# One token tile in five of the closing row additions moved from VectorE to GpSimd in a GNN and mixture-of-experts kernel

## The chip, the cores and the metric

One NeuronCore of a Trainium2 chip runs the whole program. The metric is the device time of one execution in microseconds (us). The engines are named PE (TensorE), DVE (VectorE), ACT (ScalarE), POOL (GpSimd) and SP (SyncE, which here only issues DMAs). Each runs its own list of instructions, and semaphores tie the lists together.

## What is computed

A graph layer over 3125 nodes of 256 features, then a mixture of eight experts of which each node (token) uses two:

```python
x = x + gnn(layernorm(x), W, edge_index)      # 3125 x 256, gather and segment sum over 53125 edges
tokens = layernorm(x)
probs = softmax(tokens @ router_w.T)
rw, re = top_k(probs, 2);  rw = rw / rw.sum(-1)
combine = zeros(N, 8);  combine[token, re] = rw
out = tokens
for e in range(8):
    h = gelu(tokens @ w1[e] + b1[e])
    out = out + combine[:, e] * (h @ w2[e] + b2[e])
return x + out
```

The last step per token is therefore a sum of three rows: the row `x + tokens`, and the two expert rows, each times its weight.

## The kernel before

The 3125 tokens lie in `NT` = 25 tiles of `P` = 128 partitions, with 256 fp32 values per partition. `X` holds all 25 tiles in SBUF. The 25 tiles are taken in `NB` = 5 chunks of `BT` = 5 tiles.

Up to 583 us the program computes the graph layer, routes the tokens, and runs the experts over 56 tiles of rows sorted by expert. In this expert loop DVE does two instructions a tile. L1238 (`second_hidden`) combines two tensors that lie in SBUF (`hidf` and `hid`) into the second fp16 part of the hidden rows; L1247 (`scale_rows`) reads a PSUM bank and one SBUF tensor. POOL sends each finished tile of expert rows back to a buffer in DRAM, `ybuf`, by an indirect DMA (L678), and behind the first 25 of these it does one `tensor_scalar` on a tile of `X` (L684), which adds the normalised row to the residual row.

The close comes after that, and the change lies in it. SP waits until all returned rows are in `ybuf`, and then issues five loads (L544), one a chunk, into `yplanes`, which lies in the big SBUF tensor that the profile calls `arena`: for each token its two expert rows, 128 partitions x 5 tiles x 512 fp32. Load c reports on `s_planes[c]`. DVE waits for a chunk's load and then does, per tile, two `scalar_tensor_tensor` instructions: L1266 is `X = yplanes[..., 0, :] * cw[..., 0] + X`, and L1268 is the same with the second expert row and weight. `cw` holds the two weights of each token, one scalar per partition. Both instructions have two tensors of SBUF as inputs. L1268 waits for L1266 of its tile by a semaphore (`link`), since it reads what that one wrote; the next tile's L1266 does not wait for it. L1268 counts up `s_fin`. SP waits for a chunk's five counts and issues its store from `X` to the output (L549); the last tile, which has 53 rows only, goes out in two small stores (L551, L552). The order of everything is written out by hand, and no scheduler moves it.

Of the kernel before, what the change touches and what calls it, by code (L numbers as in the profile page):

```python
# [19 lines left out]
ALU = mybir.AluOpType  # L20
# [6 lines left out]
def gnn_moe(nc, x, src, dst, W, router_w, w1, b1, w2, b2, out):  # L27
# [4 lines left out]
    NT = -(-N // P)  # L32
# [16 lines left out]
    BT = 5  # L49
    NB = NT // BT  # L50
# [13 lines left out]
    with ctx:  # L64
        def sb(name, shape, dt):
            return ctx.enter_context(nc.sbuf_tensor(name, shape, dt))

        def sem(name):
            return ctx.enter_context(nc.semaphore(name))


        X = sb("X", [P, NT, D], F32)
# [65 lines left out]
        yplanes = arena[:, 0:2 * NT * 2 * D].bitcast(F32).rearrange("p (t k d) -> p t k d", k=2, d=D)  # L138
# [95 lines left out]
        cw = moe(P, [NT, 2], F32)  # L234
# [121 lines left out]
        s_xup = sem("residual_rows_added")  # L356
# [21 lines left out]
        s_idx2 = sem("return_rows_known")  # L378
        s_planes = [sem(f"expert_rows_loaded_{c}") for c in range(NB)]
        s_fin = sem("outputs_ready")  # L380
        s_out = sem("outputs_written")

        block = ctx.enter_context(nc.Block())
# [16 lines left out]

        XUP = float(1 << 11)
        LAG = 2
        TABS = 13
        EXPO1 = float(127 + 15 + 126)
        HI = (range(0), range(0, 4), range(4, 8), range(8, 12), range(12, 2 * NE))
# [40 lines left out]
        def chunk_at(t):  # L446

            return ((t - SHIFT) // BT, (t - SHIFT) % BT) if t >= SHIFT else None
# [9 lines left out]
        def _(sp):  # L458
# [37 lines left out]
            def load_expert(e):  # L496
                for o, dram in enumerate((w1, w2)):
                    sp.dma_start(wf[:, bass.ds(e, 1), o, :].rearrange("p a (k c) -> p (a k) c", k=KD),
                                 dram[bass.ds(e, 1), :, :].rearrange("a (k p) c -> p (a k) c", p=P)).then_inc(s_ew, 16)

            load_expert(0)
            with sp.Fori(1, NE) as e:
                load_expert(e)
            sp.wait_ge(s_tabs, TABS)
            sp.dma_start(b2rep[:].rearrange("p e d -> p (e d)"),
# [37 lines left out]
            for c in range(NB):  # L543
                sp.dma_start(yplanes[:, c * BT:(c + 1) * BT, :, :], planes[:, c * BT:(c + 1) * BT, :, :]).then_inc(s_planes[c], 16)  # L544
            for c in range(NB):
                sp.wait_ge(s_fin, (c + 1) * BT)
                n = BT if c < NB - 1 else BT - 1
                t = c * BT
                sp.dma_start(out[t * P:(t + n) * P, :].rearrange("(t p) c -> p t c", p=P),  # L549
                             X[:, t:t + n, :]).then_inc(s_out, 16)  # L550
# [6 lines left out]
        def _(pool):  # L557
# [57 lines left out]
            with pool.Fori(0, NT // 5) as i:  # L615
                for q in range(5):
                    t = i * 5 + q
# [22 lines left out]
            def count_up(tile, pattern, mult, base=0):  # L640
                table(pool.iota(tile, pattern=pattern, base=base, channel_multiplier=mult,
                                allow_small_or_imprecise_dtypes=True))
# [15 lines left out]
            count_up(elist[:], [[0, MT], [1, NE]], 0)  # L658
            assert k[0] == TABS


            for c in range(NB):
# [3 lines left out]
                for q in range(BT):  # L666
                    for w in range(2):
                        t = c * BT + q
# [5 lines left out]
            for j in range(MT):  # L674
                if j % GT == 0:
                    pool.wait_ge(s_idx2, j // GT + 1)
                pool.wait_ge(s_yd, j + 1)
                pool.indirect_dma_start(ybuf, bass.IndirectOffsetOnAxis(idxI[:, j:j + 1], 0),  # L678
                                        ysb[:, j % YR, :], None, bounds_check=2 * NP - 1,
                                        oob_is_err=False).then_inc(s_ret[j % YR], 16)  # L680
                if j == 0:
                    pool.wait_ge(s_xlo, NT)
                if j < NT:
                    pool.tensor_scalar(X[:, j, :], X[:, j, :], xgain[:, j:j + 1], xshift[:, j:j + 1],  # L684
                                       ALU.mult, ALU.add).then_inc(s_xup, 1)


        @block.scalar
# [129 lines left out]
        def _(dve):  # L818
# [4 lines left out]
            def link(ins):  # L823

                count[0] += 1
                ins.then_inc(s_v, 1)
                dve.wait_ge(s_v, count[0])
# [105 lines left out]
            def layernorm_second(R):  # L933

                dve.wait_ge(s_stat, R * NT)
                me, mo, ve, vo = (stats[:, :, c] for c in (1, 4, 2, 5))
                dve.tensor_tensor(lt1[:], me, mo, ALU.add)
                link(dve.tensor_tensor(lt2[:], me, mo, ALU.subtract))
                dve.tensor_scalar(mean[:], lt1[:], 0.5, None, ALU.mult)
                dve.tensor_tensor(rstd[:], ve, vo, ALU.add)  # L940
                link(dve.scalar_tensor_tensor(lt3[:], lt2[:], 0.25, lt2[:], ALU.mult, ALU.mult))
                link(dve.scalar_tensor_tensor(lt2[:], rstd[:], 1.0 / D, lt3[:], ALU.mult, ALU.add))
                dve.tensor_scalar(lt1[:], lt2[:], EPS, None, ALU.add).then_inc(s_var, 1)
                layernorm_root(1)
# [40 lines left out]
            with dve.Fori(0, R) as r:  # L985
# [56 lines left out]
                for t in range(NT, NT + SHIFT):  # L1042
                    ab, c = chunk_at(t)
# [9 lines left out]
            layernorm_second(R)  # L1053
            dve.wait_ge(s_tabs, TABS)
            wide8 = lambda a: a.unsqueeze(2).to_broadcast([P, BT, NE])
# [172 lines left out]
            def read_notes(g):  # L1228
                at = slice(g * GT, (g + 1) * GT)
                dve.wait_ge(s_inf[g], 16 * GT)  # L1230
                link(dve.tensor_tensor(samef[:, at], infos[:, at, 1], ej[:, at], ALU.is_equal))
                link(dve.tensor_scalar(otherI[:, at], samef[:, at], -1.0, 1.0, ALU.mult, ALU.add))
                link(dve.tensor_tensor(idxI[:, at], infos[:, at, 0].bitcast(I32), otherI[:, at], ALU.add))
                dve.tensor_tensor(idxI[:, at], idxI[:, at], badI[:, at], ALU.bitwise_or).then_inc(s_idx2, 1)
# [6 lines left out]
            def scale_rows(j):  # L1241
                dve.wait_ge(s_y, j + 1)
                if j >= YR:
                    dve.wait_ge(s_ret[j % YR], 16 * (j // YR))
                if j % GT == 0:
                    chosen[0] = expert_values(mybir.EngineType.DVE, ejI, j // GT, NE - 1)
                dve.scalar_tensor_tensor(ysb[:, j % YR, :], bank[3 + j % 4][:, 0:D], yd[:, j:j + 1],  # L1247
                                         b2rep[:, bass.ds(chosen[0][j % GT], 1), :].rearrange("p o d -> p (o d)"),
                                         ALU.mult, ALU.add).then_inc(s_yd, 1)

            chosen = [None]
            dve.wait_ge(s_b2, 16)
            for j in range(MT + LAG):
                if j < MT:
                    second_hidden(j)
                    if j % GT == 0:
                        read_notes(j // GT)
                if j >= LAG:
                    scale_rows(j - LAG)

            for c in range(NB):
                dve.wait_ge(s_planes[c], 16)
                for q in range(BT):
                    t = c * BT + q
                    dve.wait_ge(s_xup, t + 1)
                    link(dve.scalar_tensor_tensor(X[:, t, :], yplanes[:, t, 0, :], cw[:, t, 0:1], X[:, t, :],  # L1266
                                                  ALU.mult, ALU.add))
                    dve.scalar_tensor_tensor(X[:, t, :], yplanes[:, t, 1, :], cw[:, t, 1:2], X[:, t, :],  # L1268
                                             ALU.mult, ALU.add).then_inc(s_fin, 1)
# [3 lines left out]
        def _(pe):  # L1273
# [123 lines left out]
            pe.wait_ge(s_round_end, 1)  # L1397
            pe.wait_ge(s_tabs, TABS)

# [52 lines left out]
            def hidden(j):  # L1452
                if j % GT == 0:
                    for u, value in enumerate(expert_values(mybir.EngineType.PE, ejI, j // GT, NE - 1)):
                        expert[j + u] = value
                pe.wait_ge(s_xt[j % XR], 16 * (j // XR + 1))
                if j >= HB:
                    pe.wait_ge(s_gelu, 2 * (j - HB + 1))
                for f in range(KD):
                    for k in range(KD):  # L1460
                        for a, (sw, sx) in enumerate(PARTS):
                            last = mm(bank[j % HB][:, f * P:(f + 1) * P],  # L1462
                                      wparts[:, bass.ds(expert[j], 1), 0, sw, k * D + f * P:k * D + (f + 1) * P].rearrange("p e w -> p (e w)"),
                                      xts[:, j % XR, sx * KD + k, :],
                                      start=(k == 0 and a == 0), stop=(k == KD - 1 and a == 2))
                last.then_inc(s_hid, 1)
# [11 lines left out]

            for j in range(MT + LAG):
                if j < MT:  # L1480
                    hidden(j)
                if j >= LAG:
                    outputs(j - LAG)

# [21 lines left out]
```

## Time and profile before

| | |
|---|---|
| median of three runs | 624.76 us (623.68 to 625.62) |
| the profiled execution: its time, and its span | 623.85 us, 621.9 us |
| DVE busy over the span | 419.8 us (68%) |
| PE busy | 393.1 us (63%) |
| ACT busy | 247.2 us (40%) |
| POOL busy | 173.0 us (28%) |
| DMA queue of SP and ACT | 48.33 MB, 33.8% of 16 engines' span |

The span runs from the first instruction of the program to the last; the time holds some 2 us more that lie around it. "Busy" counts an engine's own instructions and not its waits. Shares over the whole span say little about the close, which is only the last 35 us of it, so the rows below are of that stretch, and of the expert loop, where DVE and POOL last work beside each other.

### The profile page before, as it was taken

What the parts mean: (1) busy time and instruction counts of PE and PEld (TensorE: products, weight loads), DVE (VectorE), ACT (ScalarE), POOL (GpSimd) and SP (SyncE); (2) the same over time, 40 slices, a digit from 0 to 9 for tenths busy, and PEclk for the clock granted to TensorE, in tenths of its full rate; (3) what the DMA queues carried; (4) which work ended last, traced back from release to release, by engine and by line L of the source; (5) the groups of instructions that cost most, each with busy time, mean ns of one, the idle gap of its engine ahead of it and who ended that gap; (6) DMA issues with size and microseconds to landing.
All of it is one profiled execution on the core that took longest, in us unless ns stands there. A gap on an engine that the chain in (4) does not pass through costs nothing.

```text
span 621.9 us, 12691 instructions
## 1 busy us (share of the span) xinstructions
PE 393.1 (63%) x3866; PEld 334.9 (54%) x3866; DVE 419.8 (68%) x1029; ACT 247.2 (40%) x626; POOL 173.0 (28%) x213
## 2 busy tenths in 40 slices
PE   3000498983689999999999552403003989999500
PEld 2000398763579999999988542403003767777300
DVE  4999721659978998899657981551995455555377
ACT  0870000973755555555400422222303667677300
POOL 3310210565000000000000105415371688755500
PEclk9999955995669999999999655555556899999855
DMA  6100000001966645845790202102143568767296
GB/s 219 64 9 0 17 11 2 1 1 35 201 118 152 107 108 109 159 108 108 131 299 3 86 0 86 61 26 86 43 168 64 116 130 147 145 138 131 59 385 234
DMA packets 141510, 63.26 MB, mean 102 GB/s; under 512 B 122426, under 2 KB 134400, under 8 KB 141324
## 3 DMA queue, kind: packets, MB, share of 16 engines
q1 hardware_dynamic: 131660, 48.33, 33.8%
q0 software_dynamic: 5760, 14.14, 7.2%
q10 hardware_dynamic: 4032, 0.03, 0.4%
q8 instruction: 34, 0.56, 0.4%
q14 instruction: 24, 0.20, 0.1%
HBM read 16.99 MB, written 18.76 MB: 57 GB/s over the span
## 4 chain that ended last, share of the span: by engine, by line
PE 49%; DVE 23%; issue 9%; DMA 6%; POOL 4%; SPq 4%; ACT 3%; DVEq 1%; POOLq 0%; ACTq 0%
PE bank L1349 22%; PE bank L1462 7%; PE bank L1474 6%; PE bank L1319 5%; PE bank L1367 4%; DVE arena L891 4%; POOL dispatched_rows L669 4%; PE bank L1335 3%; DMA arena<-arena 3%; SPq L528 3%; DVE X L1266 2%; DVE X L1268 2%; DMA dispatched_rows<-arena 2%; DVE emax L1134 1%; PE bank L1325 1%
## 5 line engine op out<-in xcount | busy, mean ns | idle before, releaser
L1349 PE MATMUL bank<-arena 128*128 128x256 f16 x1250 | 149.9, 274 | 1.6 <-DMA arena<-arena 1.6
L1349 PEld LDWEIGHTS bank<-arena 128*128 128x128 f16 x1250 | 118.6, 98 | 14.9 <-issue 1.8
L742 ACT ACTIVATE arena<-bank 128x400 f16<-128x400 f32 x200 | 88.2, 507 | 82.6 <-PE bank L1367 77.5
L1462 PE MATMUL bank<-arena 128*128 128x128 f16 x672 | 62.1, 229 | 28.2 <-DMA arena<-dispatched_rows 25.2
L1023 DVE SCALAR_TENSOR_TENSOR X<-bank,rsdown,X 128x256 f32<-128x256 f32 x125 | 58.0, 480 | 30.9 <-PE bank L1349 30.7
L1462 PEld LDWEIGHTS bank<-arena 128*128 x672 | 49.2, 99 | 41.0 <-issue 31.1
L669 POOL DMA_INDIRECT dispatched_rows<-arena x50 | 49.6, 992 | 74.2 <-DVE arena L1121 48.4
L678 POOL DMA_INDIRECT expert_rows<-arena x56 | 57.4, 1026 | 43.7 <-DVE arena L1247 33.6
L1367 PE MATMUL bank<-second,arena 128*128 128x100 f16 x800 | 58.4, 225 | 16.0 <-DVE second L1014 11.0
L1367 PEld LDWEIGHTS bank<-second,arena 128*128 128x128 f16 x800 | 50.6, 107 | 21.2 <-ACT arena L742 10.1
L1014 DVE TENSOR_TENSOR arena<-iotah,second 128x2048 f16<-128x2048 f16 x50 | 60.9, 1217 | 1.5 <-PE bank L1367 1.4
L1238 DVE SCALAR_TENSOR_TENSOR arena<-arena 128x256 f16<-128x256 f32 x56 | 27.3, 487 | 46.7 <-ACT arena L807 45.5
L802 ACT ACTIVATE arena<-bank,arena 128x128 f32<-128x128 f32 x112 | 45.2, 453 | 29.5 <-PE bank L1462 26.3
L631 POOL MEMSET done<- 1x1 f32 x1 | 0.1, 89 | 190.3 <-DVE X L1023 190.3
L1474 PE MATMUL bank<-arena 128*128 x336 | 47.8, 278 | 3.4 <-DVE arena L1238 2.9
L1014 DVE TENSOR_TENSOR second<-keytab,second 128x1600 f16<-128x1600 f16 x50 | 49.3, 985 | 0.0
L1474 PEld LDWEIGHTS bank<-arena 128*128 128x128 f16 x336 | 28.1, 98 | 14.9 <-issue 5.1
L1423 PE MATMUL bank<-arena 128*128 128x40 f16 x5 | 1.1, 215 | 52.1 <-DVE arena L1100 52.1
L891 DVE TENSOR_SCALAR arena<-second,iotaf 128x416 f16 x128 | 30.5, 325 | 0.2 <-issue 0.2
L610 POOL DMA_INDIRECT wrows<-edge_table,startI x14 | 16.5, 1182 | 45.9 <-DVE startI L907 38.9
L807 ACT ACTIVATE arena<-arena 128x256 f16<-128x256 f32 x56 | 28.5, 508 | 1.8
L620 POOL TENSOR_TENSOR X<-X,second 128x256 f32 x25 | 18.2, 727 | 39.1 <-ACT second L733 38.8
(276 smaller groups left out, 566.7 us busy)
## 6 DMA issues: line engine op xcount, KB each, us to landing
arena<-expert_rows SPq DMA_DIRECT2D x5, 1280.0 KB, 12.0
second<-in_L_ffn_w SPq DMA_DIRECT2D x16, 256.0 KB, 3.8
X<-in_x SPq DMA_DIRECT2D x4, 768.0 KB
out<-X SPq DMA_DIRECT2D x4, 640.0 KB
dispatched_rows<-arena SPq DMA_DIRECT2D x9, 130.0 KB
arena<-in_L_ffn_b SPq DMA_DIRECT2D x1, 1024.0 KB, 5.0
arena<-dispatched_rows SPq DMA_TRANSPOSE x56
expert_rows<-arena POOLq DMA_INDIRECT x56
```

Source lines behind the costliest of these rows:

```text
L669: pool.indirect_dma_start(xs, bass.IndirectOffsetOnAxis(posI[:, t, w:w + 1], 0), rows16[:, c % 2, q, :].bitcast(I32), None, bounds_check=N ...
L678: pool.indirect_dma_start(ybuf, bass.IndirectOffsetOnAxis(idxI[:, j:j + 1], 0), ysb[:, j % YR, :], None, bounds_check=2 * NP - 1, oob_is_e ...
L742: act.activation(CNT[:, t % 2, :].rearrange("p (a d) -> p a d", a=NT)[:, :, g * SD:(g + 1) * SD], bank[g % CB][:, 0:NT * SD].rearrange("p ...
L802: act.activation(hidf[:, j % 2, f * P:(f + 1) * P], bank[j % HB][:, f * P:(f + 1) * P], ACT.Gelu, bias=b1t[:, f, j:j + 1], scale=tab[:, 0, ...
L891: dve.tensor_scalar(lowhot[:, bass.ds(j, 1), :].rearrange("p o c -> p (o c)"), lowh[:], iotaf[:, bass.ds(j, 1)], None, ALU.is_equal).then_ ...
L1014: last = dve.tensor_tensor(hot[:, s, :, :].rearrange("p w (c b) -> p w c b", b=2), table.rearrange("p (c b) -> p c b", b=2).unsqueeze(1).t ...
L1023: dve.scalar_tensor_tensor(X[:, a, :], half_slot(n), rsdown[:, a:a + 1], X[:, a, :], ALU.mult, ALU.add).then_inc(s_aa, 1)
L1319: mm(bank[7][:, 0:NT], lowhot[:, :, c], highhot[:, :, c], start=False, stop=False)
L1349: last = mm(half_slot(n), AT[:, d % (2 * BT), c * BT + q, :], H[:, s, d, :], start=(j == 0 and s == 0), stop=(j == BT - 1 and s == 1))
L1367: last = mm(bank[g % CB][:, 0:NT * SD].rearrange("p (a d) -> p a d", a=NT)[:, :, w * GROUP:(w + 1) * GROUP], hotlow[:, g // SPS, g % SPS * ...
L1462: last = mm(bank[j % HB][:, f * P:(f + 1) * P], wparts[:, bass.ds(expert[j], 1), 0, sw, k * D + f * P:k * D + (f + 1) * P].rearrange("p e ...
L1474: last = mm(bank[3 + j % 4][:, 0:D], hid[:, j % HB, sh, k * P:(k + 1) * P], wparts[:, bass.ds(expert[j], 1), 1, sw, k * D:(k + 1) * D].rea ...
```

## The change

In each chunk the first tile (`POOLED` = 0) is left out by DVE and done by POOL. POOL has no instruction here that scales and adds at once, so it does four: two `tensor_scalar` that multiply the two expert rows by their weights in place, and two `tensor_tensor` that add them to `X`, one after the other. The two additions each wait for what they read on a new semaphore, `s_pfin`. SP waits for four counts of `s_fin` and four of `s_pfin` per chunk before it issues the chunk's store.

```diff
             for c in range(NB):
-                sp.wait_ge(s_fin, (c + 1) * BT)
+                sp.wait_ge(s_fin, (c + 1) * (BT - 1))
+                sp.wait_ge(s_pfin, (c + 1) * 4)
                 n = BT if c < NB - 1 else BT - 1
...
+            pool.wait_ge(s_xup, NT)
+            for c in range(NB):
+                pool.wait_ge(s_planes[c], 16)
+                t = c * BT + POOLED
+                for w in range(2):
+                    pool.tensor_scalar(yplanes[:, t, w, :], yplanes[:, t, w, :], cw[:, t, w:w + 1], None,
+                                       ALU.mult).then_inc(s_pfin, 1)
+                for w in range(2):
+                    pool.wait_ge(s_pfin, c * 4 + 2 + w)
+                    pool.tensor_tensor(X[:, t, :], X[:, t, :], yplanes[:, t, w, :], ALU.add).then_inc(s_pfin, 1)
...
                 for q in range(BT):
                     t = c * BT + q
+                    if q == POOLED:
+                        continue
                     dve.wait_ge(s_xup, t + 1)
```

On POOL the program ended, before the change, with the last groups of returned rows (L678):

```order
L678 DMA expert_rows<-arena 6400x256 [waits expert_outputs_scaled,return_rows_known]
L678 DMA expert_rows<-arena 6400x256 [waits expert_outputs_scaled] x7
L64 UNCONDITIONAL_BRANCH
```

The same place after the change, where L681 is the line that was L678, and L695 and L699 are the new scalings and additions (the first two chunks of five are shown):

```order
L681 DMA expert_rows<-arena 6400x256 [waits expert_outputs_scaled,return_rows_known]
L681 DMA expert_rows<-arena 6400x256 [waits expert_outputs_scaled] x7
L695 TENSOR_SCALAR arena<-arena 128x256 [waits expert_rows_loaded_0,residual_rows_added]
L695 TENSOR_SCALAR arena<-arena 128x256
L699 TENSOR_TENSOR X<-X,arena 128x256 [waits outputs_ready_on_gpsimd] x2
L695 TENSOR_SCALAR arena<-arena 128x256 [waits expert_rows_loaded_1]
L695 TENSOR_SCALAR arena<-arena 128x256
L699 TENSOR_TENSOR X<-X,arena 128x256 [waits outputs_ready_on_gpsimd] x2
```

Nothing ahead of these instructions moved on POOL; its new work stands wholly behind the last returned row.

On SP the close before the change, from the first of the five loads on:

```order
L544 DMA arena<-expert_rows 128x5x512 x4
L549 DMA out<-X 128x5x256 [waits outputs_ready] x4
L549 DMA out<-X 128x4x256 [waits outputs_ready]
L551 DMA out<-X 48x256
L552 DMA out<-X 5x256
```

And after it:

```order
L546 DMA arena<-expert_rows 128x5x512 x4
L552 DMA out<-X 128x5x256 [waits outputs_ready_on_gpsimd,outputs_ready] x4
L552 DMA out<-X 128x4x256 [waits outputs_ready_on_gpsimd,outputs_ready]
L554 DMA out<-X 48x256
L555 DMA out<-X 5x256
```

The loads and stores keep their order and sizes; each store of a chunk has one wait more. On DVE, the pairs of L1266 and L1268 are 20 after the change where they were 25.

## Rows read from the trace of the kernel before

**Rows 1.** Chain that ended last, 583 to 622 us: start, duration, what.

```profile
by line: DVE X L1266 27.2%; DVE X L1268 26.5%; DMA arena<-expert_rows 15.6%; issue 9.3%; DMA expert_rows<-arena 5.4%; POOLq L64 3.2%; POOL expert_rows L678 1.3%; DVE arena L1247 1.3%; POOLq L678 0.1%; SPq L541 0.1%
...
586.61 2.10 DMA expert_rows<-arena
588.77 6.10 DMA arena<-expert_rows
594.89 0.50 DVE X L1266
```

**Rows 2.** Timeline of the close: start, duration, engine, line, operation, out<-in, [idle before <-releaser].

```profile
594.89 0.48 DVE L1266 SCALAR_TENSOR_TENSOR X<-arena,X 128x256 f32<-128x256 f32 x1 [10.38 <-DMA arena<-expert_rows]
595.41 0.49 DVE L1268 SCALAR_TENSOR_TENSOR X<-arena,X 128x256 f32<-128x256 f32 x1
595.81 0.48 DVE L1266 SCALAR_TENSOR_TENSOR X<-arena,X 128x256 f32<-128x256 f32 x1
...
617.41 0.48 DVE L1268 SCALAR_TENSOR_TENSOR X<-arena,X 128x256 f32<-128x256 f32 x1
617.92 0.37 SPq L549 DMA_DIRECT2D out<-X  x1
...
618.88 0.91 SPq L552 DMA_DIRECT2D out<-X  x1
```

**Rows 3.** What SP's queue waited for, 583 to 622 us: total, times, longest.

```profile
SPq L549 <- DVE X L1268: 19.9, 5, 4.2
```

**Rows 4.** The five loads, line L544: duration ns min/median/max, first and last start; landing.

```profile
L544 SPq DMA_DIRECT2D arena<-expert_rows x5: 387/520/3482, 588.8 to 593.0; - x5
...
DMA to landing us min/median/max: 6.1/12.0/15.2
```

**Rows 5.** Stretches: length, PE, PEld, DVE, ACT, POOL busy, PE clock, DMA share, GB/s.

```profile
605.00:610.00 5.00, 0.00 (x0) 0.00 (x0) 4.82 (x12) 0.00 (x0) 0.00 (x0) 0.50 1.06 395
610.00:615.00 5.00, 0.00 (x0) 0.00 (x0) 4.79 (x12) 0.00 (x0) 0.00 (x0) 0.50 0.71 249
```

**Rows 6.** POOL's operations on one tile, by line: duration ns min/median/max.

```profile
L684 POOL TENSOR_SCALAR X<-X,arena x25: 552/562/842, 484.9 to 534.2; 128x256 f32<-128x256 f32 x25
```

**Rows 7.** POOL's additions in the graph layer, by line: duration ns min/median/max.

```profile
L620 POOL TENSOR_TENSOR X<-X,second x25: 722/727/731, 109.9 to 137.7; 128x256 f32 x25
```

**Rows 8.** Timeline of the expert loop, DVE L1238 beside POOL L684, three places.

```profile
486.60 0.48 DVE L1238 SCALAR_TENSOR_TENSOR arena<-arena 128x256 f16<-128x256 f32 x1 [2.58 <-ACT arena L807]
486.68 0.83 POOL L684 TENSOR_SCALAR X<-X,arena 128x256 f32<-128x256 f32 x1
...
491.81 0.48 DVE L1238 SCALAR_TENSOR_TENSOR arena<-arena 128x256 f16<-128x256 f32 x1 [0.35 <-ACT arena L807]
492.00 0.72 POOL L684 TENSOR_SCALAR X<-X,arena 128x256 f32<-128x256 f32 x1
...
496.00 0.55 POOL L684 TENSOR_SCALAR X<-X,arena 128x256 f32<-128x256 f32 x1
```

**Rows 9.** The same timeline, four places at which L684 started first.

```profile
513.16 0.55 POOL L684 TENSOR_SCALAR X<-X,arena 128x256 f32<-128x256 f32 x1
...
513.60 0.47 DVE L1238 SCALAR_TENSOR_TENSOR arena<-arena 128x256 f16<-128x256 f32 x1
...
516.79 0.56 POOL L684 TENSOR_SCALAR X<-X,arena 128x256 f32<-128x256 f32 x1
517.09 0.54 DVE L1238 SCALAR_TENSOR_TENSOR arena<-arena 128x256 f16<-128x256 f32 x1 [0.85 <-ACT arena L807]
...
520.36 0.55 POOL L684 TENSOR_SCALAR X<-X,arena 128x256 f32<-128x256 f32 x1
520.63 0.57 DVE L1238 SCALAR_TENSOR_TENSOR arena<-arena 128x256 f16<-128x256 f32 x1 [0.82 <-ACT arena L807]
...
530.18 0.84 POOL L684 TENSOR_SCALAR X<-X,arena 128x256 f32<-128x256 f32 x1
530.20 0.48 DVE L1238 SCALAR_TENSOR_TENSOR arena<-arena 128x256 f16<-128x256 f32 x1 [0.41 <-ACT arena L807]
```

**Rows 10.** Durations of L1238, by line: ns min/median/max.

```profile
L1238 DVE SCALAR_TENSOR_TENSOR arena<-arena x56: 469/485/568, 478.9 to 582.4; 128x256 f16<-128x256 f32 x56
```

More of the change, by code:

```diff
@@ L380, in gnn_moe @@
         s_fin = sem("outputs_ready")
+        s_pfin = sem("outputs_ready_on_gpsimd")
         s_out = sem("outputs_written")
@@ L402, in gnn_moe @@
         LAG = 2
+        POOLED = 0
         TABS = 13
```

## The prediction, made before the changed kernel was run

> **What bounds the close now.** I read the chain of waits first, cut to the last 39 us, because the change touches nothing earlier. It runs from the last returned row through the first load to DVE, and from there through DVE alone: its two lines take 27.2% and 26.5% of that stretch [rows 1]. The timeline shows how tight that is. From the first L1266 at 594.89 to the end of the last L1268 at 617.89, 25 tiles take 23.0 us, 0.92 us each. L1268 starts 0.52 us after L1266 of its tile, since it waits for its result; the next L1266 starts only 0.40 us after that L1268, while it still runs [rows 2]. SP's queue confirms it from the other side: the five stores wait 19.9 us for L1268 [rows 3]. Behind DVE's end lie 0.03 us to the store's issue and then 4.0 us to the end of the span at 621.9.
>
> Next I asked what lies just under DVE. The five loads are issued from 588.8 to 593.0, and land 6.1 (first), 12.0 and 15.2 us (longest) after their issue [rows 4]. The last one is thus there at about 608.2, and the five come some 3.3 us apart, (608.2 - 594.9) / 4. DVE needs 4.6 us a chunk now, so it waits for the first load only. The DMA engines are full from 605 to 610 and 0.71 busy from 610 to 615 [rows 5]: about 3 us before DVE's end they have slack.
>
> **What the change removes.** Five of 25 tiles leave DVE: 5 x 0.92 = 4.60 us. A chunk would then take 3.68 us, still more than the 3.3 us between loads, so the loads don't eat the saving; the last chunk would start at 594.89 + 4 x 3.68 = 609.6, behind the landing at 608.2. The stores keep up too: at the 395 GB/s of the full stretch one of 0.66 MB takes 1.7 us, and they come every 3.7.
>
> **What it adds.** POOL gets 10 `tensor_scalar` and 10 `tensor_tensor` of 128x256 fp32. The first kind takes 0.552 us undisturbed (L684), the second 0.727 (L620) [rows 6, 7]. A chunk is 2 x 0.552 + 2 x 0.727 = 2.56 us, against 3.68 for DVE's four tiles, and POOL has nothing else left to do. By the durations alone POOL is hidden. SP's extra wait is long met when DVE is the later one; I give it 0.03 us, the size of the step from DVE's end to the store's issue [rows 2].
>
> **What the two do to each other** is the term that decides. In the expert loop L684 meets L1238, a DVE instruction with two SBUF tensors as inputs, the form of L1266 and L1268. Where L1238 started 0.08 us earlier, L684 took 0.83 us; where 0.19 us earlier, 0.72; alone, 0.55 [rows 8]. In both pairs the added time ends at the same moment of L1238: 0.28 - (-0.08) gives 0.36 us after its start, and 0.17 + 0.19 gives 0.36 too. So POOL is held off until DVE is 0.36 us into its 0.48. The other way round: where L1238 started 0.30 and 0.27 us into an L684 it took 0.54 and 0.57 us instead of its median 0.485; where 0.44 us into one, 0.47 [rows 9, 10]. Again a common moment, 0.30 + 0.055 and 0.27 + 0.085, about 0.355 us after L684's start. Each holds the other off, in full, for about 0.36 us. The Trainium skill states this ("SBUF — State Buffer", section "Who interferes with whom"): a DVE instruction with two SBUF inputs and a GpSimd instruction that reads SBUF exclude one another. It says the loser blocks for the whole instruction; the rows say 0.36 of 0.48 and of 0.55 us, and I sum by the rows.
>
> For the `tensor_tensor` the trace before shows no such meeting. I take 0.355 plus all of its additional duration, 0.355 + 0.175 = 0.53 us; the bounds are 0.355 (it holds no longer than a scaling) and 0.727 (its whole duration).
>
> Now DVE's stream. It holds 0.36 of each 0.52 and 0.40 us, so the free gap is 0.16 us behind L1266 and 0.04 us behind L1268. A POOL instruction that stands waiting gets in when DVE lets go, and pushes DVE's next by its hold minus the gap: a scaling by 0.195 or 0.315, an addition by 0.37 or 0.49. POOL's next instruction is ready 0.55 to 0.8 us after it got in, and one DVE instruction has gone by in between (0.355 + 0.36 = 0.715, or 0.53 + 0.36 = 0.89), so it takes the next gap, of the other kind. A chunk's four cost 0.195 + 0.315 + 0.37 + 0.49 = 1.37 us, all five 6.85 us. None of it falls into idle time of DVE, since DVE is then always behind the loads, and POOL's work on a chunk, 2.56 us plus at most 4 x 0.36 us of waiting, is 4.0 us, below DVE's 3.68 + 1.37 = 5.05.
>
> **The sum.** -4.60 + 6.85 + 0.03 = +2.3 us. DVE would end near 620.2 instead of 617.9, and the profiled time of 623.85 becomes 626.1. That execution lies 0.9 us below the median of the runs, 624.76, so against that I forecast **627.0 us**, +0.36%. In another form: 20 POOL instructions may cost DVE 4.57 / 20 = 0.23 us each before the change loses; I expect 0.34.
>
> Bounds of the term: if an addition holds 0.355 us like a scaling, the five chunks cost 5 x 1.02 = 5.1, a sum of +0.5. If it holds 0.727, 5 x (0.51 + 0.57 + 0.69) = 8.85, a sum of +4.3. If POOL only ever gets in at the wider gap (0.04 us may be too short to change hands in), 5 x (2 x 0.195 + 2 x 0.37) = 5.65, a sum of +1.1; both mild cases together give 5 x 4 x 0.195 = 3.9, a sum of -0.7.
>
> **Rivals.**
> *The two do not disturb each other in the close.* Then the sum is -4.6 us: 620.2. For it: in one pair L1238 began 0.02 us after L684 and still ran in its 0.48 us, so DVE does not always lose [rows 9]. Against it: in that pair POOL lost instead, 0.84 us, so something was still exclusive. If DVE always won, POOL could use only gaps of 0.16 and 0.04 us, too short for a hold of 0.355, and would starve until DVE runs out of work. This case decides for faster as soon as an average POOL instruction costs DVE under 0.23 us.
> *DVE wins ties often, and POOL falls behind.* POOL would then be late in the last chunk. Its 2.56 us of the last chunk can start at 608.2, DVE without delays ends at 613.3, so there are 2.5 us to spare; only if POOL lags by over a chunk does it end last. The sum lies between -4.6 and +1, near 623.5.
> *Exclusion over whole instructions*, as the page's words have it, with the durations of the rows. DVE's hold of 0.48 us then leaves a gap of 0.04 behind L1266 and -0.08 behind L1268, the pair's L1268 coming in fully behind a POOL instruction; the four cost 0.51 + 0.63 + 0.69 + 0.81 = 2.64 us, five chunks 13.2, a sum of +8.6: 633.4. Against it stands the L1238 that began 0.44 us into an L684 of 0.55 us and lost nothing [rows 9].
>
> **Chances.** A measurement of this kernel tells about 0.3% (1.9 us) from no change. I give 0.62 to the mutual holds as summed, with sums from +1.1 to +4.3; about 0.42 of that is above +1.9. The milder versions, -1.9 to +1.1, get 0.20. Little or no disturbance, with a gain over 1.9 us, gets 0.13. Above +4.3, the whole-instruction case included, 0.05, all slower. So faster 0.13, same 0.20 + 0.20 = 0.40, slower 0.42 + 0.05 = 0.47. The range leaves out the undisturbed case and the worst one: 623.3 to 629.3 us, from -1.5 to +4.5. For the likeliest case alone it is 625.9 to 629.1.
>
> **What would show it.** Everything up to the first landing unchanged, near 594.9. DVE's L1282 and L1284 (the two lines after the change) with medians above 0.48 us, many at 0.7 to 1.0, and their sum of added time near 6.9 us. POOL's scalings at 0.55 to 0.9 and additions at 0.73 to 1.1, ending near 612, well before DVE. DVE's chunks at some 5 us while POOL works, and 3.7 where it does not. The last store issued near 620.2 and released by DVE. I am wrong if DVE's instructions keep 0.48 us (no mutual hold), if the additions hold DVE for less than 0.4 us, or if the last store is released by POOL.

## The result and the profile after

The changed kernel is slower by a little: median 625.49 us over 22 runs against 624.22 us for the kernel before over its 22, a ratio of 1.0020 with a 95% interval of 1.0011 to 1.0029. That is +1.3 us (0.7 to 1.8), where +2.3 was forecast. The profiled execution took 625.94 us, its span was 624.0.

Of that execution's 2.1 us more span, 1.1 lie ahead of the close: the first load landed at 596.0 instead of 594.9, in a part of the program that the change does not touch (in the trace of a later run, whose program is the one before up to that point, it landed at 596.8). The rest is the close. This is its timeline, first where it starts, then over one period of the new pattern, DVE and POOL apart (start, duration, engine, line, operation; L1282 and L1284 are the lines that were L1266 and L1268):

```profile
596.00 0.48 DVE L1282 SCALAR_TENSOR_TENSOR X<-arena,X 128x256 f32<-128x256 f32 x1 [10.34 <-DMA arena<-expert_rows]
596.14 2.14 POOL L695 TENSOR_SCALAR arena<-arena 128x256 f32<-128x256 f32 x2 [7.41 <-DMA arena<-expert_rows]
596.52 0.58 DVE L1284 SCALAR_TENSOR_TENSOR X<-arena,X 128x256 f32<-128x256 f32 x1
```

```profile
599.30 0.94 DVE L1282 SCALAR_TENSOR_TENSOR X<-arena,X 128x256 f32<-128x256 f32 x1
600.27 0.58 DVE L1284 SCALAR_TENSOR_TENSOR X<-arena,X 128x256 f32<-128x256 f32 x1
600.78 0.47 DVE L1282 SCALAR_TENSOR_TENSOR X<-arena,X 128x256 f32<-128x256 f32 x1
601.29 0.58 DVE L1284 SCALAR_TENSOR_TENSOR X<-arena,X 128x256 f32<-128x256 f32 x1
601.79 0.47 DVE L1282 SCALAR_TENSOR_TENSOR X<-arena,X 128x256 f32<-128x256 f32 x1
602.30 0.83 DVE L1284 SCALAR_TENSOR_TENSOR X<-arena,X 128x256 f32<-128x256 f32 x1
603.05 0.94 DVE L1282 SCALAR_TENSOR_TENSOR X<-arena,X 128x256 f32<-128x256 f32 x1
```

```profile
599.94 2.10 POOL L695 TENSOR_SCALAR arena<-arena 128x256 f32<-128x256 f32 x2
602.13 1.58 POOL L699 TENSOR_TENSOR X<-X,arena 128x256 f32<-128x256 f32 x2
```

No DVE instruction of the close lasted over 0.49 us before [rows 2]. Now, against POOL's four instructions, DVE does six in 3.75 us, which took 2.75 before (three times 0.92). Four of the six are longer: 0.94 and 0.83 beside the additions (+0.46 and +0.35), 0.58 twice beside the scalings (+0.10 each). POOL waits for DVE too: its two scalings take 2.10 us here and 1.83 where nobody is beside them (the run in turns, below).

The lines of the four operations (duration ns min/median/max, first and last start), and what SP's queue waited for:

```profile
L695 POOL TENSOR_SCALAR arena<-arena x10: 1004/1062/1145, 596.1 to 612.3; 128x256 f32<-128x256 f32 x10
```

```profile
L699 POOL TENSOR_TENSOR X<-X,arena x10: 722/753/784, 598.4 to 614.2; 128x256 f32<-128x256 f32 x10
```

```profile
L1282 DVE SCALAR_TENSOR_TENSOR X<-arena,X x20: 471/475/940, 596.0 to 618.4; 128x256 f32<-128x256 f32 x20
```

```profile
L1284 DVE SCALAR_TENSOR_TENSOR X<-arena,X x20: 484/581/831, 596.5 to 619.0; 128x256 f32<-128x256 f32 x20
```

```profile
SPq L552 <- DVE X L1284: 13.6, 5, 4.5
...
SPq L549 <- POOL X L699: 6.3, 4, 2.5
```

DVE's stretch, from 596.0 to 619.44, is 23.44 us for 40 instructions. It was 23.01 for 50. Without disturbance 40 would take 18.42 (23.01 less five times 0.917), so POOL's 20 instructions cost DVE 5.0 us. Four times SP also waits for POOL (L549), but each store goes out behind a wait for DVE (L552), the last one too. So far this is +0.4 us.

The other half microsecond stands behind DVE. The span ended 4.03 us after DVE's last instruction before, and 4.53 after the change. The instructions at the close of the program (L64, which each engine runs when its list is done) show who was late. Of the kernel before, and then of the changed one:

```profile
L64 POOLq DRAIN  x1: 11266/11266/11266, 585.1 to 585.1; - x1
...
L64 SPq DRAIN  x1: 7/7/7, 621.7 to 621.7; - x1
L64 SPq EVENT_SEMAPHORE  x1: 17/17/17, 621.9 to 621.9; - x1
```

```profile
L64 POOLq DRAIN  x1: 9574/9574/9574, 614.2 to 614.2; - x1
...
L64 SPq DRAIN  x1: 7/7/7, 623.2 to 623.2; - x1
L64 SPq EVENT_SEMAPHORE  x1: 17/17/17, 623.9 to 623.9; - x1
```

Each engine closes with a DRAIN, and the last EVENT_SEMAPHORE of each comes only when all drains are through, at 621.9 before and 623.9 after. Before, POOL's last DMA ended at 587.58, and its drain at 585.1 + 11.3 = 596.3, 8.7 us later, long before SP's at 621.7. In the changed kernel POOL's last addition ended at 614.97 and its drain at 614.15 + 9.57 = 623.73, again 8.76 us later, and now 0.5 us after SP's at 623.23. The program ended with POOL's drain. The row of before was in the trace, and the prediction did not use it: it called POOL hidden.

### The profile page after: what moved, and what is told of

Read it like the earlier page. It is cut to its first block, busy times and chain, and to the rows that moved or that the text cites. A ratio compares the mean times of both kernels' runs of the same rounds, so it can differ in the third digit from the quotient of the medians.

```text
span 624.0 us, 12707 instructions
## 1 busy us (share of the span) xinstructions
PE 395.1 (63%) x3866; PEld 334.6 (54%) x3866; DVE 421.2 (68%) x1019; ACT 247.4 (40%) x626; POOL 188.8 (30%) x233
## 4 chain that ended last, share of the span: by engine, by line
PE 48%; DVE 23%; issue 9%; DMA 7%; POOL 5%; SPq 4%; ACT 3%; DVEq 0%; ACTq 0%; POOLq 0%
PE bank L1365 22%; PE bank L1478 6%; PE bank L1490 6%; PE bank L1335 5%; PE bank L1383 4%; DVE arena L905 4%; POOL dispatched_rows L672 4%; DMA arena<-arena 3%; SPq L530 2%; PE bank L1351 2%; DVE X L1282 2%; DVE X L1284 2%; DMA dispatched_rows<-arena 2%; DVE emax L1148 1%; DVE arena L1141 1%
## 5 line engine op out<-in xcount | busy, mean ns | idle before, releaser
L681 POOL DMA_INDIRECT expert_rows<-arena x56 | 56.6, 1012 | 44.7 <-DVE arena L1261 33.3
```

## The experiments

All stretches below are DVE's closing instructions, from the start of the first to the end of the last. Undisturbed, 20 pairs take 18.42 us. The runs of which a stretch is given and no ratio were measured once.

**The additions alone.**

```diff
-                for w in range(2):
-                    pool.tensor_scalar(yplanes[:, t, w, :], yplanes[:, t, w, :], cw[:, t, w:w + 1], None,
-                                       ALU.mult).then_inc(s_pfin, 1)
```

> The changed kernel with GpSimd's two scalings a chunk left out (tile 0 of each chunk is summed without its weights); its two additions stay. Theory A, mutual exclusion by the reads: each addition holds VectorE for 0.35 to 0.49 us, as seen in the changed kernel, so VectorE's 40 instructions take 18.4 + 10 x 0.42 = 22.6 us from the first to the end of the last, with about ten of them at 0.83 to 0.97 us and the rest at 0.48. Theory B, a slow-down by anything else that GpSimd's presence brings (semaphores, a shared memory rate): all instructions beside GpSimd are a little longer, and the stretch is near 18.4 + 2.5. If the additions hold like a scaling was forecast to (0.355 us), each costs 0.11 to 0.23, and the stretch is 20.1.

Measured: 22.65 us. Ten additions thus cost 4.2, 0.42 each, as theory A had it; the other instructions stayed at 0.48.

```profile
L1281 DVE SCALAR_TENSOR_TENSOR X<-arena,X x20: 485/485/973, 596.0 to 617.6; 128x256 f32<-128x256 f32 x20
```

At least half of L1281's instructions are at their usual 485 ns, and the longest at 973: the cost falls on single instructions and does not spread over all, as theory B wanted. POOL was done 7.6 us before DVE here, and the end came 4.02 us behind DVE, as before the change.

**The scalings alone.**

```diff
-                for w in range(2):
-                    pool.wait_ge(s_pfin, c * 4 + 2 + w)
-                    pool.tensor_tensor(X[:, t, :], X[:, t, :], yplanes[:, t, w, :], ALU.add).then_inc(s_pfin, 1)
```

> The changed kernel with GpSimd's two additions a chunk left out (tile 0 of each chunk is stored without its expert rows); its two scalings stay. As read from the changed kernel's trace: each scaling lets two VectorE instructions through and costs VectorE 0.10 us, so the 40 instructions take 18.4 + 1.0 = 19.4 us, and a scaling lasts 1.0 to 1.15. By the forecast's hold of 0.355 us from a scaling's start: 0.195 or 0.315 each, 20.9 us, and a scaling lasts 0.55 to 0.91.

Measured: 19.88 us, so ten scalings cost 1.5, 0.15 each: between the two figures. A scaling that fell in the wide gap (behind L1279, the pair's first) cost 0.10, one in the narrow gap 0.22 (instructions of 0.70 us). Ten lasted 0.92 to 1.21 us.

```profile
L695 POOL TENSOR_SCALAR arena<-arena x10: 922/1142/1214, 595.4 to 610.0; 128x256 f32<-128x256 f32 x10
```

**Nobody does the tile.** Tile 0 of each chunk goes out without its expert rows, and POOL has no closing work.

> Nobody does tile 0 of each chunk (its rows are stored without the expert rows): VectorE's saving alone, GpSimd idle. All theories: 20 tiles x 0.92 = 18.4 us from first to last, no instruction over 0.49 us, 4.6 us faster than before, ratio 0.9927. GpSimd's last drain ends with the stores, 4.0 us after VectorE's last; in the changed kernel it ended 4.5 us after. If that half microsecond belongs to VectorE's shorter list or to the stores and not to GpSimd's work, it is here too, and the gain is 4.1.

Measured: ratio 0.9921 (0.9907 to 0.9934), 4.9 us faster; stretch 18.65 us, 0.2 of it a wait for the second load. The end came 4.05 us after DVE. So the term for what is removed was right, and the extra half microsecond comes with POOL's work.

**In turns.**

```diff
+                dve.wait_ge(s_pfin, (c + 1) * 4)      # DVE, ahead of a chunk
...
+                if c:
+                    pool.wait_ge(s_fin, c * (BT - 1))  # POOL, ahead of a chunk
```

> Same work as the changed kernel, but VectorE waits for GpSimd's tile before it starts a chunk, and GpSimd for VectorE's four: never both at once. Exclusion theory: each scaling 0.55 us, each addition 0.73, each VectorE instruction 0.48; five times (2.65 + 3.7) is about 32 us in all. Rival: this scaling (one scalar, in place, other tensor) is itself a 1.0 us instruction whoever runs beside it; then it lasts 1.0 here too. The drain of GpSimd at the end: 0.5 us late again if GpSimd's arithmetic late in the program causes it.

Measured: one run of 641.33 us, from POOL's first to DVE's last instruction 37 us, and the durations of both when nobody is beside them:

```profile
L697 POOL TENSOR_SCALAR arena<-arena x10: 911/922/925, 597.2 to 627.9; 128x256 f32<-128x256 f32 x10
```

```profile
L1287 DVE SCALAR_TENSOR_TENSOR X<-arena,X x20: 484/485/486, 601.3 to 633.8; 128x256 f32<-128x256 f32 x20
```

Here both were wrong in part. The scaling alone is neither 0.55 us nor 1.0: it takes 0.92, while L684, a multiplication and an addition over the same shape, takes 0.55 [rows 6]. The row that I had priced it with was of another form. The additions took 0.72 as L620 had said, and of the 5 us by which the whole exceeded the expected 32, ten scalings at 0.37 more make 3.7. POOL's drain ended 1.1 us behind SP's, and the end came 5.15 us behind DVE.

**One SBUF input for DVE.** Its two closing instructions add to a PSUM bank, not to `X`, so its rows come out as other numbers (the first of the two lines is shown).

```diff
-                    link(dve.scalar_tensor_tensor(X[:, t, :], yplanes[:, t, 0, :], cw[:, t, 0:1], X[:, t, :],
+                    link(dve.scalar_tensor_tensor(X[:, t, :], yplanes[:, t, 0, :], cw[:, t, 0:1], bank[3][:, 0:D],
```

> The changed kernel, but VectorE's two closing instructions add to a PSUM bank in place of X (so its four tiles of a chunk come out as other numbers): one SBUF tensor as input each, where they had two. GpSimd's work is the same. Theory A (they exclude each other over the second SBUF read): no VectorE instruction is held, all last what they last alone, and GpSimd's scalings take 0.55 and its additions 0.73 us. Theory B (any work of both at once is slower, or DMA writes into the same memory are the cause): the same lengthening as in the changed kernel, VectorE instructions of 0.58 to 0.94 us and scalings of 1.0.

```profile
L1282 DVE SCALAR_TENSOR_TENSOR X<-arena,bank x20: 474/476/481, 595.9 to 613.2; 128x256 f32<-128x256 f32 x20
```

```profile
L695 POOL TENSOR_SCALAR arena<-arena x10: 910/922/925, 596.1 to 610.8; 128x256 f32<-128x256 f32 x10
```

```profile
L699 POOL TENSOR_TENSOR X<-X,arena x10: 721/722/726, 598.0 to 612.6; 128x256 f32<-128x256 f32 x10
```

```profile
L64 POOLq DRAIN  x1: 9517/9517/9517, 612.5 to 612.5; - x1
...
L64 SPq DRAIN  x1: 7/7/7, 618.0 to 618.0; - x1
```

This settles what the two disturb each other over. With the second SBUF input gone, all 40 DVE instructions keep 0.48 us, and POOL's take what they take alone, though both engines work through the same stretch and the same DMAs run. (The 0.55 us that I expected for the scaling is the same mistake as before; this run and the one in turns agree on 0.92.) DVE's stretch was 18.26 us. And yet the run took 624.18 us: the span ended 8 us after DVE, at 622.3, because POOL's last addition ended at 613.3 and its drain at 622.05. From DVE's first closing instruction (595.94) to the end are 26.35 us, where it was 27.04. Even with no disturbance at all, the change would have gained some 0.7 us of the 4.6.

**Interleaved order, no POOL.** The kernel before, with the next tile's first addition ahead of this tile's second:

```diff
-                for q in range(BT):
+                first = count[0]
+                for q in range(BT + 1):
                     t = c * BT + q
-                    dve.wait_ge(s_xup, t + 1)
-                    link(dve.scalar_tensor_tensor(... yplanes[:, t, 0, :] ...))
-                    dve.scalar_tensor_tensor(... yplanes[:, t, 1, :] ...).then_inc(s_fin, 1)
+                    if q < BT:
+                        dve.wait_ge(s_xup, t + 1)
+                        count[0] += 1
+                        dve.scalar_tensor_tensor(... yplanes[:, t, 0, :] ...).then_inc(s_v, 1)
+                    if q:
+                        dve.wait_ge(s_v, first + q)
+                        dve.scalar_tensor_tensor(... yplanes[:, t - 1, 1, :] ...).then_inc(s_fin, 1)
```

> The kernel before, nothing on GpSimd, with VectorE's order in a chunk changed: the first addition of the next tile is issued ahead of the second of this one, so that no instruction waits for its neighbour's result. Start to start 0.40 us throughout instead of 0.40 and 0.52: 50 x 0.40 = 20.1 us, 2.9 us less than before, ratio 0.9954. If the 0.52 is not the wait for the result but the instruction itself, nothing changes.

Measured: ratio 0.9957 (0.9941 to 0.9974), 2.7 us faster than before; stretch 19.88 us, 0.396 from start to start. As expected.

**TensorE and ScalarE in POOL's place**, with DVE's order interleaved as in the run above. TensorE adds up tile 0 in a PSUM bank, and ScalarE copies it back to `X`:

```diff
+            for c in range(NB):                        # TensorE
+                mm(bank[c][:, 0:D], identf[:], X[:, c * BT, :], start=True, stop=False)
+                pe.wait_ge(s_planes[c], 16)
+                for w in range(2):
+                    last = mm(bank[c][:, 0:D], diags[:, c, w, :], yplanes[:, c * BT, w, :], start=False, stop=(w == 1))
+                last.then_inc(s_po, 1)
...
+                    act.activation(diags[:, c, w, :], identf[:], ACT.Copy,
+                                   scale=cw[:, c * BT, w:w + 1]).then_inc(s_dg, 1)
...
+                act.wait_ge(s_po, c + 1)
+                act.activation(X[:, c * BT, :], bank[c][:, 0:D], ACT.Copy).then_inc(s_afin, 1)
```

> VectorE interleaved as in the run before this one, and the first tile of each chunk given to TensorE and ScalarE instead of GpSimd: three fp32 matmuls a tile (identity times X, two diagonals of weights times the expert rows) and one copy back from PSUM; ScalarE makes the ten diagonals while the first load is under way. Neither engine reads through VectorE's ports. Exclusion theory: VectorE undisturbed, 40 x 0.40 = 16.1 us, but the last load lands 13.3 us after the first, and four tiles behind it take 3.3: 16.6 us, and 6.3 us less than before, ratio 0.990. Rival: the extra stores and the earlier ones delay the loads, or TensorE at 0.5 of its clock (3 x 0.7 us a tile) becomes the last: then under 5 us are gained.

```profile
L1284 DVE SCALAR_TENSOR_TENSOR X<-arena,X x20: 479/480/486, 595.6 to 610.9; 128x256 f32<-128x256 f32 x20
```

```profile
L64 POOLq DRAIN  x1: 11259/11259/11259, 585.6 to 585.6; - x1
...
L64 SPq DRAIN  x1: 7/7/7, 617.4 to 617.4; - x1
```

Measured: ratio 0.9914 (0.9896 to 0.9932), 5.4 us faster than before, the fastest version. DVE was undisturbed with another engine pair working beside it, and its stretch was 16.61 us, as expected. The end came 5.5 us behind DVE and not 4.0, 1.4 us that the expected 6.3 had not counted. 1.1 of them are the issues of the two small stores of the last tile, 1.27 and 1.26 us where they were 0.50 and 0.91 before; that earlier stores still under way hold them is argued, not shown. POOL, without late work, drains early.

**POOL's tile with the interleaved order.** Both changes at once.

> The changed kernel (GpSimd with its tile in five) with VectorE's four tiles interleaved. Alone VectorE would need 40 x 0.40 = 16.1 us. Exclusion theory: the free gaps are now the narrow ones only, so the 20 GpSimd instructions cost as much as or more than in the changed kernel (5.1 us there): 21 to 23 us, slower than the interleaved kernel without GpSimd (20.1) by 1 to 3 us. Rival: VectorE keeps precedence when it has no holes, GpSimd starves and ends last, and VectorE ends near 17 us.

Measured: ratio 1.0014 (1.0003 to 1.0024), stretch 22.81 us.

```profile
L1283 DVE SCALAR_TENSOR_TENSOR X<-arena,X x20: 472/693/944, 596.6 to 618.2; 128x256 f32<-128x256 f32 x20
```

All gaps are narrow here (0.04 us), and each scaling costs 0.215 us (0.693 for 0.48) and each addition 0.46 (0.944). Together that is 5 x (2 x 0.215 + 2 x 0.46) = 6.8 us on top of 16.0: the stretch is 0.2 us shorter than before, and nearly all that the interleaving and the tile's removal had gained in it is lost. On top of that comes the drain, which ended at 624.3, 1.1 us behind SP's:

```profile
L64 POOLq DRAIN  x1: 9574/9574/9574, 614.8 to 614.8; - x1
```

So the end came 5.15 us behind DVE. From DVE's first closing instruction to the end are 27.97 us, 0.9 more than before, which is what the ratio says.

**A late memset.** The kernel before and one 0.1 us instruction of POOL behind DVE's last:

```diff
+            pool.wait_ge(s_fin, NT)
+            pool.memset(done[:], 0.0).then_inc(s_round_end, 1)
```

> The kernel before with one thing added: GpSimd sets a single value (a 0.1 us memset) once VectorE has counted its last tile. In every run so far GpSimd's closing drain ended 8.74 to 8.76 us after GpSimd's last own instruction. If that is a fixed delay behind any instruction of GpSimd, the program now ends 0.1 + 8.75 + 0.25 = 9.1 us after VectorE's last instruction where it ended 4.0 after: 5.1 us slower, ratio 1.008. Rival: the delay belongs to the indirect DMAs or to arithmetic over a tile, and a memset of one value brings none of it: no change.

```profile
619.86 0.37 SPq L549 DMA_DIRECT2D out<-X  x1
619.90 0.09 POOL L688 MEMSET done<- 1x1 f32 x1 [30.36 <-DVE X L1270]
```

```profile
L64 POOLq DRAIN  x1: 8861/8861/8861, 619.9 to 619.9; - x1
...
L64 SPq DRAIN  x1: 7/7/7, 623.6 to 623.6; - x1
```

Measured: ratio 1.0084 (1.0066 to 1.0102), 5.2 us slower. The drain ended 8.76 us after a memset of one value, and the program with it. The delay is the same behind an indirect DMA, an addition and this memset.

**Four chunks on POOL.** The last chunk is DVE's alone again.

```diff
-            for c in range(NB):
+            for c in range(NB - 1):
                 pool.wait_ge(s_planes[c], 16)
...
-                    if q == POOLED:
+                    if q == POOLED and c < NB - 1:
```

> The changed kernel, with the last chunk wholly VectorE's again: GpSimd does tile 0 of the first four chunks only. VectorE: 42 instructions and 16 GpSimd instructions beside them, 19.3 + 4 x 1.0 = 23.3 us, as long as in the changed kernel (23.4). GpSimd ends near 15.2 us after the first load's landing, its drain 8.75 later, at 24, before the stores' end at 27.3. Drain theory: the end of the program goes back to 4.0 us behind VectorE, where it was 4.5: 0.5 to 0.7 us faster than the changed kernel, 0.3 to 0.5 slower than before, ratio 1.0005 to 1.001. Rival: the half microsecond was chance of one execution; then nothing is gained against the changed kernel, ratio 1.002.

```profile
L64 POOLq DRAIN  x1: 9574/9574/9574, 609.8 to 609.8; - x1
...
L64 SPq DRAIN  x1: 7/7/7, 622.6 to 622.6; - x1
```

Measured: ratio 1.0014 (1.0001 to 1.0026). In the trace both parts came out: stretch 23.39 us, and the end 4.04 us behind DVE, POOL's drain ending at 619.4. As times, 1.0014 and the changed kernel's 1.0020 can't be told apart; the trace carries the verdict here.

**The scaling in two operations**, as L684 has them.

```diff
-cw[:, t, w:w + 1], None, ALU.mult)
+cw[:, t, w:w + 1], zrow[:, 0:1].bitcast(F32), ALU.mult, ALU.add)
```

> The changed kernel with GpSimd's scaling in another form: multiply by the weight and add a zero, both scalars from SBUF, as in the expert loop's instruction, in place of a multiplication alone. Result the same. If the form sets the duration, the scaling lasts 0.55 us alone where the one-operation form lasts 0.92, and it holds VectorE for 0.195 or 0.315 us as forecast: VectorE's stretch is 18.4 + 6.6 = 25 us, GpSimd ends some 3 us earlier, its drain is hidden again, and the sum is 1.2 us slower than the changed kernel, ratio near 1.003 to before. Rival: the tensor (another place in SBUF) sets the duration; then the scaling stays at 0.92 alone and 1.0 to 1.15 beside VectorE, and nothing changes.

```profile
599.25 1.68 POOL L695 TENSOR_SCALAR arena<-arena 128x256 f32<-128x256 f32 x2 [0.37 <-DMA arena<-expert_rows]
599.60 0.66 DVE L1284 SCALAR_TENSOR_TENSOR X<-arena,X 128x256 f32<-128x256 f32 x1
600.18 0.48 DVE L1282 SCALAR_TENSOR_TENSOR X<-arena,X 128x256 f32<-128x256 f32 x1
600.70 0.50 DVE L1284 SCALAR_TENSOR_TENSOR X<-arena,X 128x256 f32<-128x256 f32 x1
```

Measured: ratio 0.9996 (0.9983 to 1.0008), no change against before. Half of the expectation fell. The form does set the duration: the first scaling here lasts 0.74 us in DVE's company, where the other form takes 0.92 alone. The form sets the hold as well. This scaling, the first of the second chunk, started 0.16 us behind the L1282 of 599.09 and cost DVE 0.18 us, and so did the first of the first chunk, 0.14 us behind its L1282; in the changed kernel, in the same place (596.14, 0.14 us behind the L1282 of 596.00), it cost 0.10. But only two of the ten cost that much, the first of each of the first two chunks. The other eight, which followed at once on an earlier POOL instruction, cost 0.02 each, as the second of this pair does. DVE's stretch was 22.97 us and not 25, so POOL's work now cost about what it saved.

## Why the prediction was wrong

**The direction and the mutual hold were right; the size was not, and the wait for POOL's drain was missing.** The change is slower by 0.20%, below the 0.3% from which I called it slower and to which I gave the largest chance, 0.47. Of the 1.5 us between 627.0 and the measured 625.49, 0.5 lie in the base: it was 624.76 over three runs and is 624.22 over 22. The other 1.0 lie in the sum, +2.3 against +1.3. Point by point:

- *What bounds the close, and what is removed.* Right: DVE alone, the loads not in the way, 4.60 us forecast; leaving the tile out gave 4.9 (4.1 to 5.8).
- *Mutual exclusion of POOL and DVE.* Right, and shown by the run with one SBUF input. The undisturbed rival is out. So is exclusion over whole instructions, a sum of +8.6: a scaling lasts 0.92 us and costs DVE 0.10.
- *The additions.* Forecast 0.37 and 0.49 us each, measured 0.35 and 0.46. The hold that no row of before showed was taken as 0.53; by the narrow gap it is 0.46 + 0.04 = 0.50.
- *The scalings: the term that was mis-sized.* Forecast 0.195 and 0.315, measured 0.10 each, 1.0 us in all instead of 2.55. The 0.355 us that I read off [rows 9] was the hold of L684, a multiplication and an addition, and the new scaling is a multiplication alone. By the wide and the narrow gap alike (0.10 + 0.16, 0.215 + 0.04) that form holds DVE for 0.255 us. Where the scaling had L684's form and met DVE in the wide gap, it cost 0.18, near the forecast 0.195. The row was of another form, for the hold as for the duration, and I had not asked whether the form mattered.
- *Its place.* I had one DVE instruction pass between two of POOL. A scaling is 0.92 us alone and near 1.05 beside DVE, so two pass, and both scalings fall into the wide gap each time. Both mistakes made the forecast too high: by the smaller hold 1.0 us, by the place 0.6. The whole term was 6.85 us, against 23.44 - 18.42 = 5.0.
- *POOL is hidden: the step that failed outright.* I compared POOL's end with DVE's, 612 with 620, and gave the tail 0.03 us. POOL's drain takes 8.76 us from its last instruction, and SP's comes 3.79 us behind DVE (619.44 to 623.23), so POOL had to be done 4.97 us before DVE to stay out of the way. It was done 4.47 us before it, and cost 0.50.

The parts measured are thus -4.60 + 5.0 + 0.5 = +0.9 us, inside the measured 0.7 to 1.8. That +2.3 was not further off is luck: with the tail in it the sum would have been +2.8, and the missing tail made up for a part of the oversized scalings. What stays open is where in a POOL instruction its hold lies: eight of the ten two-operation scalings cost 0.02 and two cost 0.18, which no single hold explains.

## What to carry to other kernels

Before an elementwise instruction goes to GpSimd, look at whether VectorE's instructions beside it read two tensors of SBUF: if so, each pays for the other, and here 20 instructions cost VectorE 5.0 us to take 4.6 us of work off it. Price an instruction from a row of the same form: a multiplication alone and a multiplication with an addition differed here in duration and in hold. Count what follows an engine's last instruction too: an engine's end is the end of its drain, and work given to an engine that was long finished may make it the last one. And look for gaps in the bounding engine's own order first: reordering alone gained 2.7 us, and giving the same tile to TensorE and ScalarE, beside which VectorE kept its 0.48 us, gained 2.7 more.

## What the hardware showed unexpectedly

- GpSimd's closing drain ends 8.74 to 8.76 us after its last instruction, in all 13 traces: behind an indirect DMA (587.58 to 596.32), a scaling, an addition (614.97 to 623.73; 613.30 to 622.05) and a memset of one value (619.98 to 628.74). VectorE's ends 0.05 us after its last instruction (617.89 to 617.95 in the kernel before). Where GpSimd's drain ended first, the end came 4.02 to 4.05 us behind VectorE (5.5 in the run with TensorE and ScalarE, whose stores were slower to issue); where it ended 0.10, 0.49, 0.93, 1.11, 4.03 and 5.09 us behind SyncE's, the end came 4.14, 4.53, 4.98, 5.15, 8.09 and 9.15 us behind VectorE.
- A `tensor_scalar` of 128x256 fp32 on GpSimd takes 0.92 us with one operation (in turns) and 0.55 with two (L684, in the expert loop); the scalars come from SBUF in both. In the close, the version with a needless addition of zero made the kernel no slower than before, where the plain one made it 0.2% slower.
